# Prefix state of a retention layer: upper triangle in one pass over eight banks, lower blocks by transposes, tile scaling on ScalarE, token loads in a ring of three

### What does this kernel compute?

```python
xn = layernorm(x)                                   # x: 2 x 8192 x 1024
Q, K, V = xn @ Wq + bq, xn @ Wk + bk, xn @ Wv + bv  # 16 heads of 64
retained = ((Q @ K.T / 8) * mask) @ V               # mask[i, j] = 0.99 ** (i - j) for i >= j
normed = layernorm(retained) * gamma + beta
s = normed * sigmoid(xn @ Wg + bg) @ Wo + bo
g = silu(gelu(xn @ w1 + b1) @ w2 + b2)              # 1024 -> 4096 -> 1024
out = x + s * g
```

### What was edited?

M is symmetric, and only its upper triangle is computed, row r from column 128 r on. Rows 0, 1, 2, 3, 5 and 6 lie side by side in eight PSUM banks and are accumulated over all 24 tiles in one pass as the tiles come, with the column X^T c as eight matmuls of one column a tile; rows 4 and 7 follow in a second pass over the tiles in SBUF. The blocks under the diagonal are TensorE transposes of the copied blocks. T is built from row 7 up to row 0, VectorE adds the bias term as it copies each row out, and the state is accumulated row by row of T, two heads at a time, in X1. ScalarE takes the root of the variance and scales the tiles, VectorE the statistics and the reciprocal. Tokens are loaded first, in a ring of three buffers of two tiles each; the constants go out on ScalarE's queue; Wv, Wk, Wq and Wg are cast when 4, 12, 20 and 24 tiles are scaled, and M, T have a place of their own (that of Wo and of X).

```diff
     def sync_program(e):
-        for dst, src in consts:
-            e.dma_start(out=dst[:, :], in_=src[:, :]).then_inc(s_c, 16)
         for pr in range(12):
-            buf = xg01 if pr % 2 == 0 else xg23
-            if pr >= 2:
-                e.wait_ge(s_xh, 2 * pr - 2)
-            e.dma_start(out=buf[:, :], in_=xpre[:, 2048 * pr:2048 * pr + 2048]).then_inc(s_x[pr % 2], 16)
+            if pr >= 3:
+                e.wait_ge(s_xh, 2 * pr - 4)
+            e.dma_start(out=xring[pr % 3], in_=xpre[:, 2048 * pr:2048 * pr + 2048]).then_inc(s_x[pr % 3], 16)
+        e.wait_ge(s_xh, 20)
+        e.dma_start(out=xring[0], in_=xseg[:, 0:2048]).then_inc(s_x[0], 16)
         e.wait_ge(s_xh, 22)
...
     def gpsimd_program(e):
+        e.dma_start(out=cpreB[:, :], in_=cpre[:, :]).then_inc(s_cb, 16)
+        e.wait_ge(s_xh, 4)
+        e.dma_start(out=WvS(0, 8192), in_=Wv.ap()).then_inc(s_wv, 16)
+        e.wait_ge(s_xh, 12)
...
+        e.dma_start(out=WkS(0, 8192), in_=Wk.ap()).then_inc(s_wk, 16)
+        e.wait_ge(s_xh, 20)
+        e.dma_start(out=WqS(0, 8192), in_=Wq.ap()).then_inc(s_wq, 16)
+        e.wait_ge(s_xh, 24)
...
-        e.dma_start(out=WkS(0, 8192), in_=Wk.ap()).then_inc(s_wk, 16)
-        e.dma_start(out=WvS(0, 8192), in_=Wv.ap()).then_inc(s_wv, 16)
-        e.wait_ge(s_m, 32)
-        e.dma_start(out=WqS(0, 8192), in_=Wq.ap()).then_inc(s_wq, 16)
-        e.wait_ge(s_sp, 8)
         e.dma_start(out=WgS(0, 8192), in_=Wg.ap()).then_inc(s_wg, 16)
+        e.wait_ge(s_t, 8)
         e.dma_start(out=WoS(0, 8192), in_=Wo.ap()).then_inc(s_wo_ld, 16)
         e.dma_start(out=w1b[:, :], in_=w1.ap()).then_inc(s_w1h, 16)
         e.dma_start(out=w2b[:, :], in_=w2.ap()).then_inc(s_w2h, 16)
...
+        def scale_shift(i, buf):
...
+                v.bn_stats(bnst[:, 12 * t:12 * t + 6], xb[:, 0:512])
+                v.bn_stats(bnst[:, 12 * t + 6:12 * t + 12], xb[:, 512:1024]).then_inc(s_dv, 1)
...
+                v.bn_aggr(mvc[:, 2 * t:2 * t + 2], bnst[:, 12 * t:12 * t + 12]).then_inc(s_var, 1)
...
+            v.reciprocal(y, vpe[:, c0:c0 + 2]).then_inc(s_dv, 1)
...
+            v.scalar_tensor_tensor(b, mean, -1.0, y, ALU.mult, ALU.mult).then_inc(s_ab, 1)
...
+        def deviation(i):
...
+            a.activation(vpe[:, c0:c0 + 2], var, AF.Sqrt, bias=epsS[:, 0:1]).then_inc(s_sdv, 1)
+        def scaled_tokens(i, buf):
...
+                    a.activation(XH(1024 * (2 * i + t), 1024), src, AF.Identity, bias=b, scale=y).then_inc(s_xh, 1)
...
-        for o in range(3):
-            for j in range(8):
...
-            for at in range(NDM):
...
-                    for ns in range(2):
-                        mm(p[:, 512 * ns:512 * ns + 512], identS[:, :], MS(1024 * at + 512 * ns, 512), True, False)
-                for j in range(8):
-                    jt = 8 * o + j
-                    for ns in range(2):
-                        ins = mm(p[:, 512 * ns:512 * ns + 512], XH(1024 * jt + 128 * at, 128),
-                                 XH(1024 * jt + 512 * ns, 512), j == 0 and o == 0, j == 7)
-                ins.then_inc(s_m, 1)
+        t.wait_ge(s_cb, 16)
+        for jt in range(NPT):
+            f = jt == 0
+            t.wait_ge(s_xh, jt + 1)
+            upper_row(jt, 0, X0[:, 0:512], 0, 512, f)
+            upper_row(jt, 0, X0[:, 512:1024], 512, 512, f)
+            upper_row(jt, 1, X1[:, 0:512], 128, 512, f)
+            upper_row(jt, 1, X1[:, 512:896], 640, 384, f)
+            upper_row(jt, 2, X2[:, 0:512], 256, 512, f)
+            upper_row(jt, 2, X2[:, 512:768], 768, 256, f)
+            upper_row(jt, 3, X3[:, 0:512], 384, 512, f)
+            upper_row(jt, 3, X3[:, 512:640], 896, 128, f)
+            upper_row(jt, 5, X3[:, 640:1024], 640, 384, False)
+            upper_row(jt, 6, X2[:, 768:1024], 768, 256, False)
+            for r in range(NDM):
+                ins = mm(X1[:, 896 + r:897 + r], XH(1024 * jt + 128 * r, 128), cpreB[:, jt:jt + 1], False, jt == NPT - 1)
+        ins.then_inc(s_m, 1)
+        t.wait_ge(s_ma, 2)
+        for jt in range(NPT):
+            upper_row(jt, 4, X0[:, 0:512], 512, 512, jt == 0)
+            ins = upper_row(jt, 7, X0[:, 512:640], 896, 128, jt == 0)
...
+        t.wait_ge(s_wv, 16)
+        t_row(7)
+        block_transposes(4, pTX[1], 0).then_inc(s_tm, 1)
+        t.wait_ge(s_ta, 6)
+        t_row(6)
         t.wait_ge(s_wk, 16)
+        s_rows(7)
+        t_row(5)
         own_transposes(0, 0)
+        s_rows(6)
...
```

More of the change, by code:

```diff
@@ L228, in build_nc @@
     X3 = st.enter_context(nc.psum_tensor("pX3", [128, 1024], F32))
[L229 to L232, removed]
+    pTX = [X0[:, 0:512].bitcast(BF16), X0[:, 512:1024].bitcast(BF16)]
+    pTM = [X1[:, 0:512].bitcast(BF16), X1[:, 512:1024].bitcast(BF16)]
+    pT = [X3, X2]
+    pZ = X0[0:1, :]
+    pST = X1
     pPJ = [X0[:, 0:512], X0[:, 512:1024], X1[:, 0:512]]
@@ L251, in build_nc @@
     s_dv = SEM("s_dve_order")
+    s_eps = SEM("s_eps")
+    s_var = SEM("s_var")
+    s_sdv = SEM("s_stddev")
+    s_ab = SEM("s_scale_shift")
     s_xh = SEM("s_xh")
-    s_mr = SEM("s_mr")
     s_m = SEM("s_m")
[L255 to L259, removed]
+    s_ma = SEM("s_m_copied_act")
+    s_md = SEM("s_m_copied_dve")
+    s_tm = SEM("s_m_transposed")
+    s_ta = SEM("s_m_lower")
+    s_t = SEM("s_t")
+    s_td = SEM("s_t_copied")
+    s_zp = SEM("s_z_summed")
     s_z = SEM("s_z")
@@ L323, in sync_program @@
     def sync_program(e):
-        for dst, src in consts:
-            e.dma_start(out=dst[:, :], in_=src[:, :]).then_inc(s_c, 16)
         for pr in range(12):
-            buf = xg01 if pr % 2 == 0 else xg23
-            if pr >= 2:
-                e.wait_ge(s_xh, 2 * pr - 2)
-            e.dma_start(out=buf[:, :], in_=xpre[:, 2048 * pr:2048 * pr + 2048]).then_inc(s_x[pr % 2], 16)
+            if pr >= 3:
[3 more added lines that the diff above has]
+        e.dma_start(out=xring[0], in_=xseg[:, 0:2048]).then_inc(s_x[0], 16)
         e.wait_ge(s_xh, 22)
[L332 to L335, removed]
+        e.dma_start(out=xring[1], in_=xseg[:, 2048:4096]).then_inc(s_x[1], 16)
+        e.wait_ge(s_xnb, 2)
+        e.dma_start(out=xring[0], in_=xseg[:, 4096:6144]).then_inc(s_x[0], 16)
         for g in range(NG + 1):
@@ L548, in normed @@
             v.tensor_tensor(r, r, shift.unsqueeze(1).broadcast_to([128, 4, 256]), ALU.add).then_inc(s_u, 1)
[L551 to L556, removed]
-            for t in range(2):
-                jt = 2 * pr + t
-                v.wait_ge(s_dv, dv)
-                v.tensor_tensor(nrT[:, c0 + t:c0 + t + 1], nrY[:, c0 + t:c0 + t + 1],
-                                cpreS[:, jt:jt + 1], ALU.mult).then_inc(s_dv, 1)
+        def scale_shift(i, buf):
+            nonlocal dv
+            for t in range(2):
+                xb = buf[:, 1024 * t:1024 * t + 1024]
+                v.bn_stats(bnst[:, 12 * t:12 * t + 6], xb[:, 0:512])
+                v.bn_stats(bnst[:, 12 * t + 6:12 * t + 12], xb[:, 512:1024]).then_inc(s_dv, 1)
+                dv += 1
+                if t == 0 and i > 0:
+                    v.wait_ge(s_sdv, i)
+                v.wait_ge(s_dv, dv)
+                v.bn_aggr(mvc[:, 2 * t:2 * t + 2], bnst[:, 12 * t:12 * t + 12]).then_inc(s_var, 1)
+            mean = mvc.rearrange("p (t two) -> p t two", two=2)[:, :, 0:1]
+            c0 = 2 * (i % 2)
+            y, b = nrY[:, c0:c0 + 2], nrT[:, c0:c0 + 2]
+            if i >= 2:
+                v.wait_ge(s_xh, 2 * i - 2)
+            v.wait_ge(s_sdv, i + 1)
+            v.reciprocal(y, vpe[:, c0:c0 + 2]).then_inc(s_dv, 1)
+            dv += 1
+            v.wait_ge(s_dv, dv)
+            if i < 12:
+                v.tensor_tensor(y, y, cpreS[:, 2 * i:2 * i + 2], ALU.mult).then_inc(s_dv, 1)
@@ L572, in vector_program @@
-        own_tile(0, 0)
-        own_tile(0, 1)
-        v.wait_ge(s_b, ALL_B)
[L575 to L584, removed]
+            v.scalar_tensor_tensor(b, mean, -1.0, y, ALU.mult, ALU.mult).then_inc(s_ab, 1)
@@ new lines, in scale_shift @@
+            v.wait_ge(s_ab, i + 1)
+        for pr in range(12):
+            v.wait_ge(s_x[pr % 3], 16 * (pr // 3 + 1))
+            if pr == 0:
+                v.wait_ge(s_c, ALL_C)
+            scale_shift(pr, xring[pr % 3])
+        v.wait_ge(s_m, 1)
+        v.tensor_copy(MS(1152, 512), X1[:, 0:512]).then_inc(s_md, 1)
+        v.tensor_copy(MS(1664, 384), X1[:, 512:896]).then_inc(s_md, 1)
+        v.tensor_copy(mcolF[:, :], X1[:, 896:904]).then_inc(s_md, 1)
+        v.tensor_copy(mcolB[:, :], X1[:, 896:904]).then_inc(s_md, 1)
@@ new lines, in vector_program @@
+        v.tensor_copy(MS(3456, 512), X3[:, 0:512]).then_inc(s_md, 1)
+        v.tensor_copy(MS(3968, 128), X3[:, 512:640]).then_inc(s_md, 1)
+        v.tensor_copy(MS(5760, 384), X3[:, 640:1024]).then_inc(s_md, 1)
+        for g in range(2):
+            v.wait_ge(s_x[g], 16 * 5)
+            scale_shift(12 + g, xring[g])
+        v.wait_ge(s_b, ALL_B)
+        v.wait_ge(s_md, 3)
+        for at in range(7, 0, -1):
```

(173 more changed lines are left out.)

74 lines of the change are left out of this document (24 added, 50 removed).

### What did one profiled run look like?

One profiled execution on the slowest core, in us unless ns is written; L12 is line 12 of the kernel. 1 busy time (PEld: TensorE's weight loads), 2 busy tenths in 40 slices (PEclk: granted clock), 3 DMA queues, 4 the chain that ended last, 5 costly groups with the idle time before them and its releaser, 6 DMA issues.

```text
span 1290.1 us, 19230 instructions; the slowest of 8 cores (1284.7 to 1290.1 us)
## 1 busy us (share of the span) xinstructions
PE 1018.9 (79%) x7034; PEld 623.2 (48%) x7034; DVE 393.9 (31%) x849; ACT 324.4 (25%) x698; POOL 231.0 (18%) x242
## 2 busy tenths in 40 slices
PE   0179989698951699999996603999999999999991
PEld 0024433465631456656553102766666666766660
DVE  0577600235632359568455300010101010010101
ACT  0012222113320243353344201222212222222210
POOL 1000000002310234144145200011303031111203
PEclk9999999599976799999997656999999999999996
DMA  9432202399999710110000197001112020202111
GB/s 145 138 120 109 98 1 39 76 147 117 123 118 115 117 67 1 67 50 18 34 18 17 49 309 277 1 34 66 50 50 99 1 98 1 99 28 72 49 50 49
DMA packets 15853, 100.54 MB, mean 78 GB/s; under 512 B 3092, under 2 KB 3476, under 8 KB 11796
## 3 DMA queue, kind: packets, MB, share of 16 engines
q0 software_dynamic: 3952, 35.93, 18.5%
q1 hardware_dynamic: 11668, 55.01, 12.4%
q10 hardware_dynamic: 144, 8.39, 1.9%
HBM read 110.08 MB, written 33.55 MB: 111 GB/s over the span
## 4 chain that ended last, share of the span: by engine, by line
PE 60%; DVE 14%; another core or an unknown queue 7%; DMA 7%; issue 6%; POOL 2%; ACT 2%; DVEq 1%; SPq 0%; ACTq 0%; POOLq 0%
PE pX L786 59%; DMA xg<-xseg 4%; DMA xg<-xpre 2%; POOL xg L408 2%; DVE bnst L453 2%; DVE bnst L454 1%; DVE Pm L477 1%; DVE xg L647 1%; DVE xg L644 1%; ACT xg L782 1%; PE pX L801 1%; ACT hT L775 1%; DVE mvc L457 1%; DVE xg L528 1%
## 5 line engine op out<-in xcount | busy, mean ns | idle before, releaser
L786 PE MATMUL pX<-xnT,WB 128*128 128x256 bf16 x3584 | 425.9, 279 | 69.6 <-issue 54.0
L786 PEld LDWEIGHTS pX<-xnT,WB 128*128 128x128 bf16 x3584 | 349.6, 100 | 135.9 <-issue 83.5
L786 PE MATMUL pX<-WB,hT 128*128 128x512 bf16 (+1 forms) x1088 | 242.3, 374 | 39.1 <-ACT WB L679 39.1
L786 PEld LDWEIGHTS pX<-WB,hT 128*128 128x128 bf16 x1088 | 106.7, 98 | 160.6 <-issue 40.7
L786 PE MATMUL pX<-WB 128*128 128x512 bf16 (+3 forms) x896 | 153.9, 327 | 35.9 <-DVE Pm L477 31.4
L644 DVE SCALAR_TENSOR_TENSOR xg<-pX,xg 128x1024 f32<-128x1024 f32 x16 | 19.6, 1224 | 505.9 <-ACT xg L782 464.0
L775 ACT ACTIVATE hT<-pX,b1Ts 128x256 bf16<-128x256 f32 x256 | 99.5, 479 | 207.7 <-PE pX L786 207.7
L786 PEld LDWEIGHTS pX<-WB 128*128 128x128 bf16 (+2 forms) x896 | 67.6, 105 | 118.9 <-issue 60.4
L408 POOL TENSOR_TENSOR xg<-sld,xg 128x1024 f32<-128x1024 f32 x16 | 37.4, 2337 | 454.9 <-DVE xg L647 401.7
L477 DVE TENSOR_TENSOR Pm<-pX,maskS 128x384 bf16<-128x384 f32 x128 | 65.0, 549 | 83.5 <-PE pX L786 83.4
L786 PE MATMUL pX<-WB,xg 128*128 128x512 bf16 x256 | 66.1, 397 | 13.1 <-POOL xg L400 12.5
(11 more groups left out here) (99 smaller groups left out, 750.8 us busy)
## 6 DMA issues: line engine op xcount, KB each, us to landing
xg<-xpre SPq DMA_DIRECT2D x12, 1024.0 KB, 5.9
xg<-xseg SPq DMA_DIRECT2D x8, 1024.0 KB, 5.9
w1b<-w POOLq DMA_DIRECT2D x1, 8192.0 KB, 109.8
w2b<-w POOLq DMA_DIRECT2D x1, 8192.0 KB, 186.8
s_scr<-WB SPq DMA_DIRECT2D x16, 512.0 KB, 2.9
xg<-xseg SPq DMA_DIRECT2D x16, 512.0 KB, 4.7
sld<-s_scr SPq DMA_DIRECT2D x16, 512.0 KB, 3.3
out<-sld POOLq DMA_DIRECT2D x16, 512.0 KB, 3.0
```

The source lines that it names most:

```text
L786: return t.matmul(o, lhsT, rhs, start=start, stop=stop, skip_group_check=True, **kw)
```

### What were the times without the change?

| | |
|---|---|
| median of 3 runs | 1357.72 us (1292.75 to 1392.39) |
| the profiled execution's own time | 1291.87 us |
| its span on the slowest core | 1290.1 us |
| spans of the 8 cores | 1284.7 to 1290.1 us |
| TensorE matmul busy | 1018.9 us, 79% |
| VectorE, ScalarE, GpSimd busy | 393.9, 324.4, 231.0 us |
| DMA | 100.54 MB, mean 78 GB/s |

### Faster or slower?

New time over old: 0.922, so faster.

| | before | after |
|---|---|---|
| median | 1325.63 us (4 runs, 1292.75 to 1392.39) | 1192.76 us (4 runs, 1190.54 to 1249.92) |
| ratio after to before, 95% interval | | 0.922 [0.9198, 0.9242] |
| profiled execution: own time, slowest core's span | 1291.87, 1290.1 us | 1192.26, 1190.7 us |
| spans of the 8 cores | 1284.7 to 1290.1 us | 1174.5 to 1190.7 us |
| TensorE matmul busy | 1018.9 us | 944.3 us |

Both medians hold executions in which some cores ran at a lower granted clock (after the change the one of 1249.92 us); the ratio leaves these out. With 1292.75 and 1293.55 us before and 1190.54 to 1193.27 us after, the change is worth 99 to 103 us; the spans of the two profiled executions lie 99.4 us apart.

What follows compares the result with a forecast made beforehand. The prediction took the whole prefix, mostly TensorE's work, to lie on the path; ending it at about 150 us, some 100 sooner, plus 5 to 15 behind it, gave about 1185 from 1291.87, 1190 with margin, range 1155 to 1255.

Steps and rivals of the forecast that it cites:

- a margin of 5 us: Whole kernel: about 1185 us raised to 1190, for a half-clocked TensorE between late loads.
- All of the prefix lies on the path: Prefix before the change: nothing else can run until its state is built, so all of it, to 250.96 us, counts.
- VectorE starts at about 13 us: Start of the prefix: first tokens no longer wait for two casts, so VectorE starts at about 13 us instead of 40.
- A pair costs VectorE 4.5 us: Pass over prefix tiles: four statistics of 0.69 us and small steps a pair; 12 pairs take 54 us, TensorE keeping pace.
- Casts of 16 us, of which half show, 18 us: Pass over prefix tiles: casts of Wv and Wk hold up loads; with three buffers half shows, 18 us.
- The pass ends at 88 us: First pass over the prefix tiles: start, pairs and visible casts together end at about 88 us.
- 62 us from there to the end of the prefix: Behind the pass: second pass 10, T 30, state rows, transposes, z and copies 17, waits 5; prefix ends at about 150.
- 5 to 15 us behind the prefix, from casts of w1 and w2 that start sooner: After the prefix: without Wg ahead, these casts start 16 us sooner relative to the projections, counted as 5 to 15 us.
- The other side: Casts inside the pass: each could hold up a load like that of 49.57 us; three, 150 us, leave about 1300.

### Why was the prediction right?

The forecast was 1190 us and the kernel takes 1192.76; the range of 1155 to 1255 holds it. That it comes within 3 us is in part luck: the pass over the tiles ended 18 us later than forecast, the stretch behind it was 10 us shorter, and a margin of 5 us covered most of the rest.

The main cause of the 99 us: the matrix M = X^T X of the prefix is complete 60.9 us sooner (115.6 us instead of 176.5), as TensorE computes little more than half of it and takes each tile as it comes, from a VectorE with half the work on it. The first projection comes 94.3 us sooner, and this splits into three: the last tile is ready at 102.7 us instead of 144.6 (41.9 us), M is complete 12.9 us behind it instead of 31.9 (19.0 us), and from there to the first projection it is 42.6 us instead of 75.9 (33.3 us). Before, TensorE needed 100.7 us for M from the eighth tile on (75.8 to 176.5 us), in three blocks, of which each waited for eight tiles; after, M follows the tiles one by one. Runs show that TensorE's work on M, its taking of tiles one by one, and VectorE's pace each count. With the lower blocks computed by matmuls again and all else kept, the kernel took 1227.27 us, 34.5 more; with TensorE waiting for eight tiles at a time, 1204.44, 11.7 more; with the tile scaling back on VectorE, 1215.42, 22.7 more. These three need not add up, and no run put M's three passes back as they were.

The other large part, the 33.3 us between M and the first projection, was read from the traces alone, and no run undid any of it. TensorE's busy time there fell from 57.1 to 37.5 us and its idle time from 18.9 to 5.2. Its bias matmuls (eight pairs of 0.5 us) and the eight transposes of the column of M one by one (5.6 us) are gone. The wait for the segment's tokens of 8.94 us, and the state built head by head with a copy between the pairs of heads (236.8 to 252.4 us), have been taken up among the rows of T. And the granted clock of this stretch, 0.80 before, is 1.00. How much each is worth is open.

Point by point, as the prediction put it:

- "All of the prefix lies on the path." Right: of the 99.4 us between the two spans, 94.3 had been gained at the first projection.
- "VectorE starts at about 13 us." It started at 19.04 us. The step looked only at the tokens; by the profile it was the constants, now issued by ScalarE's queue, of which the last was issued at 13.03 and landed at 18.95 us. The term is short by 6 us.
- "A pair costs VectorE 4.5 us." 4.42 us (from 20.3, four statistics of 0.6 to 0.7 us and the steps behind them, to the next pair), against 8.62 before. Right. TensorE, counted at 2.3 us a tile, took 1.88, and kept the pace.
- "Casts of 16 us, of which half show, 18 us." Half of two casts of 16 us would be 16. Wv and Wk took 23.0 and 22.5 us among the loads, and VectorE waited 13.02 and 13.60 us. The term measured 27 us. With the casts issued at the start instead, the kernel took 1191.21 us: at the pace that VectorE has now, their cost was the same in both places.
- "The pass ends at 88 us." 106.3 us. The terms named (13, 54 and 18) add up to 85, which leaves 3 us for all else. Besides the 15 us above, that is too little for what lies behind the last pair's statistics: the root, the scaling on ScalarE (2.38 us for two tiles) and TensorE's last two tiles (3.6 us).
- "62 us from there to the end of the prefix." 51.9 us. The second pass with its transposes took 9.3 (10 forecast), T 29.0 (8 rows of 3.62 us; 30 forecast); the remaining work and waits came to 13.6 us where 22 were counted, since state rows, own transposes and copies lie between rows of T. Of the 18 us by which the pass was late this gave 10 back: 150 forecast, 158.2 measured.
- "5 to 15 us behind the prefix, from casts of w1 and w2 that start sooner." Up to the load of w1 it was 7.1 us on the slowest core and 5.2 by the medians of the eight. With the cast of Wg put back behind T the kernel took 1198.05, 5.3 us more, and the median stretch was 4.6 us longer again: the place of that cast is the cause. The size was at the lower end: w2's cast ended 16 us sooner relative to the first projection (172.8 against 189.0 us), as counted, but the stall only 7 us sooner. In the kernel before it had ended over 10 us ahead of that cast, so its end isn't tied to it.
- The other side, each cast holding up a load by some 50 us, did not come: two loads took 19.63 and 20.17 us. The load of 49.57 us went beside the casts of w1 and w2, four times as large.

What the prediction didn't see is how little the parts add up. VectorE at 8.62 us a pair took 34.5 us for eight tiles, and TensorE 34.9 us for their M with the column sums (141.6 to 176.5 us in the last block): the kernel before was balanced. With only the order of its loads changed (tokens first, the casts deferred) it took 1272.08 us, 18.7 less (three of the four executions within 1 us, the fourth 18 more); in the kernel after, deferring the casts is worth nothing; the faster VectorE saves 50 us of its own time and 22.7 of the kernel's.

### What carries over to other kernels?

Before a stage is made faster, look which of its feeders stands close behind it: here TensorE and VectorE took 34.9 and 34.5 us for the same eight tiles, so that neither, made faster alone, could have brought its whole saving (argued from these numbers, not run). Using the symmetry of a product takes nearly half of TensorE's columns away (4,608 of 8,192 are left), and it also comes close to fitting in the accumulators (4,096 columns), so that the product can follow its input tile by tile; what doesn't fit is paid in full behind the last tile. A weight cast that shared the queues with paced loads cost the same ahead of them and among them, and cost nothing that VectorE waited for where VectorE was half as fast: look at the pace of the consumer before moving a cast.

### What did the runs show of the hardware?

A 1 MB token load, 5.9 us in the median before, took 20 us beside a cast of Wv or Wk (2 MB written) and 46 to 50 us while the casts of w1 and w2 within DRAM (8 MB written each) were under way. Most loads of the pass were slower, not only these two: the eight into xg had a median of 13.9 us. The timeline of VectorE in the kernel after:

```profile
55.68 0.69 DVE L570 BATCH_NORM_STATS2 bnst<-hT 128x6 f32<-128x512 f32 x1 [13.02 <-DMA hT<-xpre]
...
87.14 0.69 DVE L570 BATCH_NORM_STATS2 bnst<-xg 128x6 f32<-128x512 f32 x1 [13.60 <-DMA xg<-xpre]
```

By the Trainium skill ("DMA: Bandwidth & Descriptors", "Queues, rings and completion order") each DMA engine takes turns between its queues, a packet at a time. If each turn were worth the same, such a load would take about 12 us beside one cast, twice its median (an estimate). The traces show 20 and more, so here they were not; what a packet of each queue holds, no trace shows.

The issue of small constants beside three token loads isn't always quick. The thirteenth of fourteen took ScalarE's queue 4.70 us, where the others took 0.3 to 1.2; with the casts of Wv and Wk issued at the start too, 11.70 us. In the kernel before, where the same constants went out on SyncE's queue ahead of the tokens, none took over 0.94 us. What holds the thirteenth up isn't shown.

```profile
8.30 4.70 ACTq L777 DMA_DIRECT2D gmTs<-gmT  x1
```

```profile
8.39 11.70 ACTq L775
```

After each stall TensorE starts at about half speed: the first tile after 13.37 us of idling took 3.47 us and the next 2.62, against 1.84. The granted clock was 0.61 over these (61.4 to 68.0 us), a mixture of the two levels, 1.2 and 2.4 GHz. But the figure doesn't show every slow start: the very first tile of the kernel after took 3.27 us and that of the kernel with the casts of Wv and Wk issued at the start 3.47, in stretches with a granted clock of 1.00. Over the first 106.3 us the granted clock was 0.87, while with those casts at the start, where the pass is not interrupted, it reads 1.00 over its 60.3 us. The end of the pass was the same, as the pass waits for tiles.

The first tile of the kernel after, and that of the kernel with the casts at the start:

```profile
26.06 3.27 PE L872 MATMUL pX<-WB 128*128 128x512 bf16 x10 [26.06 <-ACT WB L763]
```

```profile
52.72 3.47 PE L870 MATMUL pX<-WB 128*128 128x512 bf16 x10 [52.72 <-ACT WB L761]
```

The rows below are of stretches of the kernel after, of the kernel before, and of the kernel with the casts at the start. Each gives the length, the busy time and count of TensorE, its weight loads, VectorE, ScalarE and GpSimd, then the granted clock, the share of the DMA engines and GB/s.

```profile
0.00:106.30 106.30, 50.66 (x425) 29.39 (x432) 40.10 (x108) 33.30 (x37) 6.41 (x15) 0.87 0.74 188
106.30:115.60 9.30, 7.72 (x74) 5.15 (x75) 5.32 (x13) 4.90 (x9) 0.00 (x0) 1.00 1.02 196
115.60:158.20 42.60, 37.45 (x251) 19.68 (x253) 15.02 (x20) 10.85 (x15) 1.64 (x3) 1.00 0.32 76
```

```profile
176.40:252.40 76.00, 57.06 (x347) 27.91 (x345) 9.18 (x28) 14.26 (x21) 0.53 (x1) 0.80 0.21 42
```

```profile
45.70:106.00 60.30, 48.53 (x432) 28.63 (x432) 40.10 (x108) 33.29 (x37) 2.86 (x4) 1.00 0.61 193
```

In the middle stretch of the kernel after the DMA share is 1.02, with the casts of Wq and Wg under way. The row of the kernel before is its stretch from M to the first projection, and answers to the third row of the kernel after: a granted clock of 0.80 against 1.00.

The cores also lie further apart than before: the first projection came between 251.3 and 252.4 us on the eight cores, and comes between 151.7 and 160.3 us after the change. VectorE on core 2 starts at 17.32 us and waits 10.10 and 11.66 us for its two late loads, where core 6 has 19.04, 13.02 and 13.60: the 6.4 us between their first projections are in these three. In the kernel before, VectorE started within 39.1 to 40.2 us on all cores and met no wait of this kind. A stage paced by loads shows how unevenly the cores are served.
